# Another order for loads, context rounding and the first q' projections in an eight-core cross-attention kernel

**Profiler page.** One profiled execution on the slowest core, in us unless ns is written; L12 is line 12 of the kernel. 1 busy time (PEld: TensorE's weight loads), 2 busy tenths in 40 slices (PEclk: granted clock), 3 DMA queues, 4 the chain that ended last, 5 costly groups with the idle time before them and its releaser, 6 DMA issues.

```text
span 187.6 us, 3271 instructions; the slowest of 8 cores (185.6 to 187.6 us)
## 1 busy us (share of the span) xinstructions
PE 156.6 (83%) x917; PEld 137.7 (73%) x917; DVE 121.1 (65%) x227; ACT 75.4 (40%) x205; POOL 70.3 (37%) x79
## 2 busy tenths in 40 slices
PE   5617998999999999999999929997979973886523
PEld 6517987999889998999999918996879862743311
DVE  1364366586774483773633998499515899999551
ACT  3241278748455434454364634740002877000010
POOL 4071065204302000010279997049700895492000
PEclk9975699999999999999999996596555695556755
DMA  4899997000000000000028000000002920000000
GB/s 70 254 267 321 335 252 168 8 0 3 0 0 3 0 3 3 0 0 3 5 86 356 9 0 3 0 0 0 3 0 31 336 86 2 0 0 0 0 0 14
DMA packets 6990, 12.31 MB, mean 66 GB/s; under 512 B 1117, under 2 KB 4094, under 8 KB 6846
## 3 DMA queue, kind: packets, MB, share of 16 engines
q1 hardware_dynamic: 6974, 12.12, 22.1%
HBM read 12.01 MB, written 0.10 MB: 65 GB/s over the span
## 4 chain that ended last, share of the span: by engine, by line
PE 57%; DVE 15%; issue 13%; DMA 8%; SPq 3%; ACT 2%; DVEq 1%; ACTq 0%
PE bank L1222 9%; DVE state L1011 9%; PE bank L1207 6%; PE bank L1188 4%; DMA decay<-wq 4%; PE bank L1224 4%; PE bank L1249 4%; PE bank L1250 4%; PE bank L1265 3%; DMA ct<-bc_scratch 3%; PE bank L1198 3%; PE bank L1191 3%; PE bank L1197 3%; PE bank L1194 3%; PE bank L1171 1%
## 5 line engine op out<-in xcount | busy, mean ns | idle before, releaser
L1222 PE MATMUL bank<-rows,ptH 128*128 128x386 f32 (+1 forms) x104 | 33.9, 381 | 4.4 <-DVE ptL L903 3.6
L892 DVE TENSOR_REDUCE cmax<-bank 128x1 f32<-128x384 f32 (+2 forms) x32 | 18.2, 569 | 23.2 <-PE bank L1198 22.8
L1011 DVE TENSOR_TENSOR_SCAN state<-decay,state 128x528 f32<-128x528 f32 x16 | 28.3, 1810 | 0.0
L1303 PE MATMUL bank<-decay,ident 128*128 128x256 f32 x56 | 23.5, 582 | 5.8 <-DVE decay L1016 4.9
L1224 PE MATMUL bank<-rows,ptL 128*128 128x194 f32 (+1 forms) x104 | 26.5, 255 | 0.0
L700 ACT ACTIVATE ptH<-bank 128x384 fp32r<-128x384 f32 (+1 forms) x32 | 16.6, 517 | 24.2 <-PE bank L1207 23.7
L903 DVE TENSOR_TENSOR ptL<-bank,ptH 128x384 fp32r<-128x384 f32 (+1 forms) x32 | 18.8, 589 | 7.6 <-ACT ptH L700 6.8
L1222 PEld LDWEIGHTS bank<-rows,ptH 128*128 128x128 f32 (+1 forms) x104 | 20.0, 193 | 4.8 <-issue 4.8
L1303 PEld LDWEIGHTS bank<-decay,ident 128*128 128x128 f32 x56 | 15.4, 294 | 10.6 <-issue 8.0
L1224 PEld LDWEIGHTS bank<-rows,ptL 128*128 128x128 f32 (+1 forms) x104 | 20.3, 195 | 0.0
L632 POOL TENSOR_TENSOR decay<-dt_part,negA 128x512 f32<-128x512 f32 x13 | 16.2, 1266 | 9.8 <-DVE dt_part L983 9.6
(11 more groups left out here) (218 smaller groups left out, 292.6 us busy)
## 6 DMA issues: line engine op xcount, KB each, us to landing
bcr<-bc_scratch SPq DMA_DIRECT2D x4, 512.0 KB, 7.8
ct<-bc_scratch SPq DMA_DIRECT2D x4, 512.0 KB, 7.2
decay<-wq SPq DMA_DIRECT2D x4, 256.0 KB, 7.8
decay<-wk SPq DMA_DIRECT2D x4, 256.0 KB, 7.8
wo_s<-wo SPq DMA_DIRECT2D x1, 1024.0 KB, 12.5
state<-ctxT SPq DMA_DIRECT2D x4, 192.0 KB, 6.2
bcr<-ctx SPq DMA_DIRECT2D x2, 288.0 KB, 9.8
state<-ctxT SPq DMA_DIRECT2D x2, 256.0 KB, 5.4
```

The costliest lines, as they stand in the source:

```text
L892: ins = dve.tensor_reduce(cmax[:, t % 2, c:c + 1], bank[c][:, 0:n], AX.X, ALU.max)
L1011: dve.tensor_tensor_scan(out=flat, data0=dA[p][:, h, s, :].rearrange("p s q -> p (s q)"), data1=flat, initial=0.0, op0=ALU.mult, op1=ALU.a ...
L1222: pe.matmul(o_bank[:, 0:RW], ptH[i % PT_BUFS][0:m, k, :], rows[0:m, k0 + k, :], start=k0 + k == 0, stop=False)
L1303: last = pe.matmul(red_ps[p][h], ident[:], dA[p][:, h, s0:s0 + per, 1:], start=i == half[0] and s0 == s.start, stop=i == half[-1] and s0 + ...
```

**Timings so far.**

| what | value |
|---|---|
| time, median of 3 runs | 189.96 us (189.34 to 190.01) |
| the profiled execution, span of its slowest core | 187.6 us |
| spans of the eight cores | 185.6 to 187.6 us |
| TensorE / VectorE / ScalarE / GpSimd busy | 83% / 65% / 40% / 37% |
| TensorE busy and granted clock, 7 to 14 us | 2.20 of 7.00 us, 0.85 |
| TensorE busy and granted clock, 14 to 22 us | 6.91 of 8.00 us, 0.50 |
| TensorE busy and granted clock, 40 to 60 us | 20.00 of 20.00 us, 1.00 |
| first score product of tile 2 / of tile 7 starts at | 36.96 us / 99.08 us |

**Task.**

```python
x = x + xattn(layernorm(x), ctx, Wq, Wk, Wv, Wo, bo)   # x: 64 x 256, ctx: 1601 x 192 per core
#   q = x@Wq, k = ctx@Wk, v = ctx@Wv in 16 heads of 64; softmax(q k^T / 8) v; @Wo + bo
x = x + ssm(layernorm(x), ...)      # rmsnorm, projections, softplus, scan over 64 tokens with 64 states
x = x + mx_linear(layernorm(x), ...)  # both operands rounded to FP6 in blocks of 32, then x@w.T + bias
```

**Modification.** The loads, the rounding of the context's columns, the projections of q and q' and a few single steps take other places. Work that changes engine: the rounding of `ctH` goes from VectorE to ScalarE, the remainder of `ctT` from GpSimd to VectorE. TensorE's new order at the start is q group 0, q' group 0, scores of tile 0 in chunks 0 to 2, q group 1, chunk 3, q' group 1, tile 1; q groups 2 and 3 follow in step 5, their q' in steps 6 and 8.

```diff
-LATE_QK = {4 + k: EARLY_Q + 1 + k for k in range(QGROUPS - EARLY_Q - 1)}   # {4: 2, 5: 3}
-WO_STEPS, OP_STEP = (6, 10), 14
-FWQ_STEPS = [step for step in range(7, 4 * TILES) if step % 4 != 2]
+LATE_Q, LATE_QK = 5, {6: 2, 8: 3}
+WO_STEPS, OP_STEP = (8, 10), 14
+FWQ_STEPS = [step for step in range(11, 4 * TILES) if step % 4 != 2]
...
-    Q_BANK, QP_BANK = [bank[4], bank[5], bank[4]], [bank[6 + j % 2] for j in range(QGROUPS)]
+    Q_BANK, QP_BANK = [bank[4], bank[5], misc], [o_bank, misc, misc, misc]
... loads (SyncE)
-            for j in range(EARLY_Q, QGROUPS):
-                load_q(j)
-            for g in range(NG):
+            load_q(1)
+            for g in range(2):
                 load_rows(g)
+            for j in range(2, QGROUPS):
+                sp_.dma_start(wq[:, j], wq_d[j]).then_inc(s_wq[j], 16)
+            for g in range(2, NG):
+                load_rows(g)
+            for j in range(2, QGROUPS):
+                sp_.dma_start(wk[:, j], wk_d[j]).then_inc(s_wk[j], 16)
+            (xb and the three vectors, from behind the small weights to here)
             sp_.dma_start(wo[:], wo_d).then_inc(s_wo, 16)
... GpSimd
-            for c, (c0, n) in enumerate(CHUNKS):
-                pool.wait_ge(s_ctTh, c + 1)
-                low = ctT[DT:P, c0:c0 + n]
-                pool.tensor_tensor(low, ctB[DT:P, c0:c0 + n], low.bitcast(F32), ALU.subtract).then_inc(s_ctT, 1)
-            pool.wait_ge(s_ctT, NG)
... ScalarE
-            def columns_tail(c):
+            def columns_high(c):
                 c0, n = CHUNKS[c]
                 act.wait_ge(s_ct[c], 32)
+                act.activation(ctH[:, c0:c0 + n], ctA[:, c0:c0 + n], ACT.Copy).then_inc(s_ctH, 1)
                 act.activation(ctT[:, c0:c0 + n], ctB[:, c0:c0 + n], ACT.Copy).then_inc(s_ctTh, 1)
...
-            for c in range(NG):
-                columns_tail(c)
-            for j in range(EARLY_Q):
-                qprime_high(j)
-            place_q(1)
+            columns_high(0)
+            qprime_high(0)
+            for c in range(1, NG):
+                columns_high(c)
...
+                    if t == 1 and c == 0:
+                        qprime_high(1)        # between the exponentials of chunks 1 and 2 of tile 0
...
-                    if t == 0 and c == 0:
-                        qprime_high(EARLY_Q)
-                    if t == 0 and 1 <= c <= 2:
-                        rows_high(c - 1)
-                    if t == 0 and c == NG - 1:
+                    if t == 0 and c == 2:
+                        place_q(1)
+                    if t == 1:
+                        rows_high(c)
+                    if step == LATE_Q:
                         place_q(2)
-                    if t == 1 and c <= 1:
-                        rows_high(c + 2)
... VectorE
-            def columns(c):
+            def columns_low(c):
                 c0, n = CHUNKS[c]
-                dve.wait_ge(s_ct[c], 32)
-                dve.tensor_copy(ctH[:, c0:c0 + n], ctA[:, c0:c0 + n]).then_inc(s_ctH, 1)
                 dve.wait_ge(s_ctH, c + 1)
                 dve.tensor_tensor(ctL[:, c0:c0 + n], ctA[:, c0:c0 + n], ctH[:, c0:c0 + n].bitcast(F32),
                                   ALU.subtract).then_inc(s_ctL, 1)
+                dve.wait_ge(s_ctTh, c + 1)
+                low = ctT[DT:P, c0:c0 + n]
+                dve.tensor_tensor(low, ctB[DT:P, c0:c0 + n], low.bitcast(F32), ALU.subtract).then_inc(s_ctT, 1)
...
-            for c in range(NG // 2):
-                columns(c)
-            for j in range(EARLY_Q):
-                qprime_low(j)
-            place_q(1)
-            for c in range(NG // 2, NG):
-                columns(c)
+            columns_low(0)
+            qprime_low(0)
+            for c in range(1, NG):
+                columns_low(c)
... TensorE
             project_q(0)
-            for j in range(EARLY_Q):
-                project_qk(j)
-            project_q(1)
+            project_qk(0)
...
-                    if t == 0 and c == 1:
-                        project_qk(EARLY_Q)
+                    if t == 0 and c == 2:
+                        project_q(1)
                     if t == 0 and c == NG - 1:
+                        project_qk(1)
+                    if step == LATE_Q:
                         project_q(2)
                     if step in LATE_QK:
                         project_qk(LATE_QK[step])
```

More of the change, by code:

```diff
@@ L496, in _ @@
                 load_columns(c)
-            for j in range(EARLY_Q, QGROUPS):
-                load_q(j)
-            for g in range(NG):
+            load_q(1)
+            for g in range(2):
                 load_rows(g)
+            for j in range(2, QGROUPS):
[4 more added lines that the diff above has]
+                sp_.dma_start(wk[:, j], wk_d[j]).then_inc(s_wk[j], 16)
+            sp_.dma_start(xb[:], x_d).then_inc(s_xb, 16)
+            for dst, src in ((bo_r[:], bo_d.partition_broadcast(NQ)), (cols[:], cols_d),
+                             (bias_r[:], fb_d.partition_broadcast(NQ))):
+                sp_.dma_start(dst, src).then_inc(s_vec, 16)
             sp_.dma_start(wo[:], wo_d).then_inc(s_wo, 16)
@@ L505, in _ @@
                 sp_.dma_start(dst, src).then_inc(s_small, 16)
[L506 to L509, removed]
             sp_.dma_start(fw[:], fw_d.rearrange("p h d -> p (h d)")).then_inc(s_fw, 16)
@@ L938, in fw_step @@
                     dve.wait_ge(s_fw, 16)
-                    dve.wait_ge(s_qp, QGROUPS)
                     dve.wait_ge(s_cleared, 1)
@@ L1106, in _ @@
                         add_out(t - 3)
+                    if t == 0 and c == 1:
+                        place_q(1)
                     if t == 0 and c == NG - 1:
-                        qprime_low(EARLY_Q)
+                        qprime_low(1)
+                    if step == LATE_Q:
                         place_q(2)
@@ L1148, in project_q @@
                 b, (j0, j1) = Q_BANK[batch], Q_BATCHES[batch]
+                if batch == 2:
+                    pe.wait_ge(s_qpL, 2 * len(RUNS))
                 for j in range(j0, j1):
@@ L1161, in project_qk @@
                 need = min(j1 for _, j1 in Q_BATCHES if j < j1)
-                wait(pe, s_qpL, (j - 1) * len(RUNS))
+                if j >= 2:
+                    pe.wait_ge(s_qpL, j * len(RUNS))
                 pe.wait_ge(s_qdA, need)
@@ L1216, in pv_group @@
                 if t == 0 and g == 0:
-                    pe.wait_ge(s_qpL, QGROUPS * len(RUNS))
+                    pe.wait_ge(s_qpL, EARLY_Q * len(RUNS))
                 if g == 0:
@@ L1343, in _ @@
                         scores(t, c)
-                    if t == 1 and c == 0:
-                        pe.wait_ge(s_qdA, QGROUPS)
-                        pe.wait_ge(s_qdD, QGROUPS)
                     if 1 <= t < TILES:
@@ L1391, in _ @@
                         pe.wait_ge(s_xbc, 1)
+                        pe.wait_ge(s_qpL, QGROUPS * len(RUNS))
                         wait(pe, s_misc, misc_turn("xb", 0))
```

**Outcome.** Change in run time: +5.0%.

The changed kernel takes 198.6 us (median of 4 runs, 197.96 to 199.19) against 189.65 for the kernel before (4 runs): a ratio of 1.0504, 95% interval 1.0468 to 1.0539. It is 5% slower. The profiled execution took 198.04 us; the spans of its cores are 191.4 to 196.5 us. Medians are of all executions, ratios leave out the few in which a whole die ran longer at a lower clock (one of the kernel before, two of the last experiment).

The account below looks back on a forecast made before the run. TensorE was taken as bounded at the start by a load, idle 4.99 us until wq group 1 lands. About 4 us gained there and 4 lost before tile 7 gave 189.7 us, range 186.7 to 192.2.

Parts of the forecast that it names:

- the price of this wait: Before tile 7: late thirteenth rounding releases GpSimd at about 97.5, tile 6's exponential moves to about 102.5; about 4 us lost.
- the early gain: At the start: tile 1's first product at about 20.4 us instead of 25.80, gain 5.4; about 4 should reach step 25.
- fewer gaps: In tile 1: fewer gaps on TensorE may return some 0.5 us.
- the projection that moved into them: Projection of q groups 2 and 3 moves behind tile 1's first product and takes 1.9 us back.
- The objection that the prediction named: Late GpSimd delays scans, part of early gain lost in tile 1's crowded ScalarE: 192 us; slower overall had chance 0.32.

Follow-up runs that it names:

- the last experiment: Changed kernel with GpSimd's wait moved to the second state-space stage and the first four wo sums back in step 6: 191.23 us, ratio 1.0122 to the kernel before.

**Why the prediction was wrong: the mechanism was there, the price and the early gain were mis-sized.**

The forecast was 189.7 us, nearly as likely slower as faster: 4 us gained at the start, 4 lost before tile 7. Measured is 198.6 us against 189.65.

**The main cause is the thirteenth rounding of the FFN weight, which moved from step 23 to step 27, and the wait of GpSimd's first state-space operation for it.** With that wait alone moved to a later stage the changed kernel took 191.57 us, 1.1% above the kernel before instead of 5.0%; with the late rounding alone put into the kernel before, that one took 196.1 us, 3.7% above. The price runs through four engines: VectorE ends the rounding, GpSimd is released at 97.48, ScalarE's softplus waits 5.33 us for it, tile 6's exponential stands behind the softplus, and TensorE waits 4.33 us.

**The step that failed first: the price of this wait.** The prediction found the chain and timed it well (GpSimd released at 97.5, the exponential at 102.5, 4 us lost; measured 97.48, 102.53 and 4.33). It then took the stall for the whole cost. Measured is 7.0 us for the late rounding alone, whose stall is 3.99 us: TensorE comes out of the stall at the lower clock. In the changed kernel tile 7's 512-column products of the first chunk follow each other every 0.42 to 0.43 us on all eight cores, instead of 0.24; from 104 to 112 us the granted clock is still 0.50 on four cores and 0.75 to 0.99 on the others, where it was 0.90 to 1.00 before. By the medians of the cores tile 7 begins 5.6 us late and its last chunk 9.2 us late, and the 3.6 us between the two are not waiting but slower products. With 16 products of no use put into the gap the clock stayed at 1.00, the last chunk began 3.6 us earlier and the kernel took 195.76 us, 3.7% above the kernel before instead of 5.0%: about 2.5 us of the end are the clock's. By these ratios, as an estimate, the loss of 5.0% is some 2.6% for the stall itself, 1.3% for the clock behind it and 1.1% for the rest of the change. The Trainium skill says in TensorE: Matmul & The Clock Gate, section "HAM oscillation — how this bites in real kernels", that products behind a long wait start at the lower of two clock levels, 1.2 instead of 2.4 GHz. The traces agree: the clock was 0.50, the lower level, behind a wait of 4.33 us, and 1.00 where the 16 products left a wait of 0.58 us.

**The step that failed second: the early gain.** Tile 1 was forecast at 20.4 us instead of 25.80, and 4 us were to reach the later tiles. The 25.80 is that of the core with the latest start, while the median of the cores is 24.45; and the new start is 21.71, since on five of eight cores TensorE scored the first three chunks of tile 0 at the lower clock (products 0.43 and 0.32 us apart on the slowest): there the last columns were rounded at 15.73 us, but their chunk began at 18.13, behind those products and the projection of q group 1. On the three cores that ran at 1.00 from 12 to 18 us tile 1 did begin as forecast, at 19.89 to 20.34. By the medians 2.74 us are gained. The prediction then gave tile 1 half a microsecond for fewer gaps. Instead tiles 1 and 2 took 3.7 us more than before: 1.7 for the projection that moved into them, which was forecast, and over half of the rest in new waits of 0.3 to 0.6 us each, for work that ScalarE, GpSimd and VectorE now do later, inside the tiles. Tile 3 began 1.2 us later than before; on two cores that kept the full clock throughout it began at 45.99 us, against 46.05 on the one such core of the kernel before, so that even there nothing was left of the gain. With GpSimd's wait moved out of the way, all the rest of the change is a loss of about 1% and no gain of 2%.

**What stays open.** With GpSimd's wait moved and ScalarE's sums over the output weight `wo` put back where they were as well, tile 3 came 0.7 us earlier in relation to tile 1 on the cores at full clock, but the time did not fall (191.23 us, 1.2% above before). On four of the eight cores the clock fell to 0.64 to 0.78 in tile 1, behind a new idle time of 1.9 us, and these cores set the time; no edit isolated this, nor the lower clock at the start.

**The objection that the prediction named**, a late GpSimd that holds up the scans as well and an early gain lost in tile 1's crowded ScalarE, at 192 us, was half right: the early gain was lost in tiles 1 and 2. What came on top of the stall was TensorE's clock, which the prediction did not price at all. The scans were late as well (the first at 117.2 us instead of 109.5 on the slowest cores); what that costs by itself was not tried.

**What to carry to other kernels.**

When an operation moves to a later step, look up every wait on its counter, the waits for its last increment above all: here one changed line, a list of steps, held an engine that was off the critical path until it was on it. Price a new stall of TensorE with what follows it, not by its length: 4.0 us of standing, made alone, cost 7.0. And measure a gain at the start where the kernel runs in its steady order (here tile 3), by the median of the cores: work taken from ahead of the first tile comes back in the next ones.

**What the runs showed of the hardware.**

The same stall of 4.3 us cost the cores of one execution differently. In the changed kernel all eight cores came out of it at the lower clock, but four stayed at 0.50 until after 112 us and needed 12.0 us from tile 7's first product to its last chunk, while two rose to 1.00 near 104 us and needed 9.0 (7.85 in the kernel before, by the medians). Those two ended at 191.4 us and the four at 196.1 to 196.5; about 2.1 us of that difference they had ahead when tile 7 began, since they had also kept the full clock at the start. The full clock was kept by products that compute nothing; such a 128x128 product of fp32 stands in the record as two passes of 0.11 us (68 passes in 7.6 us), which must be known to fit them into a gap.
